# Routing weights divided once, the last block's maxima added by products from on-chip memory, and all slot tables replaced

## The diff under test

Three things change. The routing no longer divides the exponentials by their sum: the six largest are chosen from the exponentials themselves, and one division by (chosen sum + 1e-20 times the full sum) follows; three VectorE operations go, and two others absorb a multiplication. For batches 14 and 15 the maxima stay in on-chip memory: the score product has depth 96, and two further products of depth 8 and 256 columns each, with a constant matrix `pick` that selects a head's row, add the negated maxima to the same bank. The trip through DRAM is gone for these two batches only. And all slot tables are set anew.

```diff
-    return dict(top=..., keep_exp=at + 7, ..., take_v=at + 9, ...
+    return dict(top=..., keep_exp=at + 5, ..., take_v=at + 10, ...
-WKV_PLAN = wkv_plan(0, (9, 24), (12, 25), 48, (59, 63), 65, 69, 74)
-WKV_FIRST = wkv_plan(0, (9, 17), (14, 17), 40, (48, 49), 54, 57, 62)
+WKV_PLAN = wkv_plan(0, (12, 24), (12, 25), 48, (59, 63), 65, 69, 74)
+WKV_FIRST = wkv_plan(0, (8, 12), (13, 16), 39, (46, 47), 50, 55, 59)
-WKV_SLOTS = (FIRST_SLOT, 4, 80, 155, 230)
-ATTN_SLOTS = (83, 99, 158, 174, 192, 209, 232, 251, 267, 290, 307, 325, 348, 359, 382, 393)
+WKV_SLOTS = (FIRST_SLOT, 5, 80, 155, 230)
+ATTN_SLOTS = (83, 99, 158, 174, 194, 210, 234, 250, 267, 291, 308, 327, 348, 359, 382, 393)
-LAST_PLAN = plan_of(11, 1.0, 1, 6, 1.0, 3, 2, 6, 11, 8, 24)
-K_LOAD, K_HIGH, K_LOW, K_OUT, K_IN = -15, -12, -11, -10, -7
+LAST_PLAN = plan_of(11, 1.0, 1, 2, 1.25, 3, 2, 6, 7, 6, 18)
+K_LOAD, K_HIGH, K_LOW, K_OUT, K_IN = -23, -12, -11, -8, -2
-SPLIT_SLOTS = (-21, -19, -18, -16, -15, -14, -7, -4, -3, 1, 10, 14, 15, 18, 19, 25, 29, 35, 41, 42, 46, 47, 50, 52, 58)
+SPLIT_SLOTS = (-21, -20, -19, -17, -16, -15, -10, -5, -3, 1, 10, 14, 15, 16, 19, 25, 29, 34, 38, 41, 43, 45, 50, 51, 54)
+PICK_SLOT = 79
-MOE_FIRST = dict(pe=(0, 1, 2), dve=(1, 2), act=(0, 1), pool=(1,))
-X_LEAD = 9
+MOE_FIRST = dict(pe=(0, 1, 2), dve=(1, 2), act=(0,), pool=(0, 1))
+X_LEAD = 23
...
+        pick = arena[0:HEADS, 0:2 * FEAT].bitcast(F16).rearrange("k (h t) -> k h t", h=HEADS)
+        late_shift = [arena[0:HEADS, 2 * FEAT + i * P:2 * FEAT + (i + 1) * P].bitcast(F16) for i in range(BATCH - FIRST_LAST)]
...
-                if a == plan["shift"] + 1:
+                if a == plan["shift"] + 1 and m < FIRST_LAST:      # SyncE: the trip through DRAM
...
-                    if m >= 1:
+                    if 1 <= m < FIRST_LAST:
                         act.wait_ge(shift_out, 16 * m)
-                    nc.scalar.activation(shift[:, :], misc_ps[0:HEADS, 0:FEAT], ACT.Copy,
-                                         scale=-1.0 / SHIFT_UNIT).then_inc(misc_read, 1)
+                    dst = shift[:, :] if m < FIRST_LAST else late_shift[m - FIRST_LAST]
+                    nc.scalar.activation(dst, misc_ps[0:HEADS, 0:FEAT], ACT.Copy, scale=-1.0 / SHIFT_UNIT).then_inc(misc_read, 1)
...
-                    link(nc.vector.tensor_reduce(small[:, 0, 0:nb], ex[:, 0:nb, :], AX_X, ALU.add))
-                    link(nc.vector.reciprocal(small[:, 1, 0:nb], small[:, 0, 0:nb]))
-                    nc.vector.tensor_tensor(probs[:, 0:nb, 0:EXPERTS], ex[:, 0:nb, :],
-                                            small[:, 1, 0:nb].unsqueeze(2).to_broadcast([P, nb, EXPERTS]), ALU.mult).then_inc(probs_ready, 1)
+                    nc.vector.tensor_reduce(small[:, 0, 0:nb], probs[:, 0:nb, 0:EXPERTS], AX_X, ALU.add).then_inc(total_ready, 1)
...
-                    link(nc.vector.tensor_scalar(small[:, 2, 0:nb], small[:, 2, 0:nb], 1e-20, None, ALU.add))
+                    link(nc.vector.scalar_tensor_tensor(small[:, 2, 0:nb], small[:, 0, 0:nb], 1e-20, small[:, 2, 0:nb], ALU.mult, ALU.add))
                     link(nc.vector.reciprocal(small[:, 3, 0:nb], small[:, 2, 0:nb]))
-                    link(nc.vector.tensor_scalar(small[:, 3, 0:nb], small[:, 3, 0:nb], ROUTE_SCALE, None, ALU.mult))
-                    nc.vector.tensor_tensor(route[:, 0:nb, :], route[:, 0:nb, :],
-                                            small[:, 3, 0:nb].unsqueeze(2).to_broadcast([P, nb, EXPERTS]), ALU.mult).then_inc(route_set, 1)
+                    nc.vector.scalar_tensor_tensor(route[:, 0:nb, :], route[:, 0:nb, :], ROUTE_SCALE,
+                                                   small[:, 3, 0:nb].unsqueeze(2).to_broadcast([P, nb, EXPERTS]), ALU.mult,
+                                                   ALU.mult).then_inc(route_set, 1)
...
+                    depth = STACK + 2 if m < FIRST_LAST else STACK
+                    ins = nc.tensor.matmul(dst[:, :], ks[i][0:depth, p, st * P:(st + 1) * P], qz[i][0:depth, p, :], start=True,
+                                           stop=m < FIRST_LAST)
+                    if m >= FIRST_LAST:
+                        for half in range(2):
+                            ins = nc.tensor.matmul(dst[:, half * FEAT:(half + 1) * FEAT], pick[:, p + PAIRS * half, :], late_shift[m - FIRST_LAST],
+                                                   start=False, stop=half == 1)
```

More of the change, by code:

```diff
@@ L52, in half_steps @@
 def half_steps(at):
-    return dict(top=(at, at + 1, at + 3, at + 3), keep=at + 5, take=at + 5, own=at + 7, keep_exp=at + 7,
-                take_exp=at + 7, clamp=at + 9, own_exp=at + 9, den=at + 9, take_v=at + 9, now_v=at + 11, num=at + 12,
-                y_sum=at + 14, den_sum=at + 15, inverse=(at + 15, at + 17, at + 18, at + 19), y=at + 20,
+    return dict(top=(at, at + 1, at + 3, at + 3), keep=at + 5, take=at + 5, own=at + 7, keep_exp=at + 5,
+                take_exp=at + 7, clamp=at + 9, own_exp=at + 9, den=at + 9, take_v=at + 10, now_v=at + 11,
+                num=at + 12, y_sum=at + 14, den_sum=at + 15, inverse=(at + 15, at + 17, at + 18, at + 19), y=at + 20,
                 y_turn=at + 22)
@@ L273, in build @@
         lmax = sb("lmax", [P, BB])
-        ex = sb("ex", [P, BB, EXPERTS])
         small = sb("small", [P, 4, BB])
@@ L379, in build @@
         inverse_ready = sem("inverse_ready")
-        probs_ready = sem("probs_ready")
+        total_ready = sem("total_ready")
         top8_ready = sem("top8_ready")
@@ L422, in build @@
         qz_in = [sem(f"qz_in{i}") for i in range(QK)]
+        pick_set = sem("pick_set")
         shift_out = sem("shift_out")
@@ L718, in weights @@
                                          ACT.Copy).then_inc(w_hi_ready, 1)
+                if slot == PICK_SLOT:
+                    act.wait_ge(w_lo_ready, TILES)
+                    nc.scalar.activation(pick, eye_sb[0:HEADS, 0:HEADS].unsqueeze(2).to_broadcast([HEADS, HEADS, P]), ACT.Copy,
+                                         scale=SHIFT_UNIT).then_inc(pick_set, 1)
             def attention(m, a):
@@ L812, in wkv @@
                     act.wait_ge(misc_read, misc_no[("gate", n)])
-                    nc.scalar.activation(ex[:, 0:nb, :], lg[:, 0:nb, :], ACT.Exp, scale=1.0 / W_SCALE).then_inc(logits_exp, 1)
+                    if n >= 1:
+                        act.wait_ge(chosen_ready, n)
+                    nc.scalar.activation(probs[:, 0:nb, 0:EXPERTS], lg[:, 0:nb, :], ACT.Exp, scale=1.0 / W_SCALE).then_inc(logits_exp, 1)
                 if w == plan["route"]:
@@ L1057, in wkv @@
                     dve.wait_ge(logits_exp, n + 1)
-                    link(nc.vector.tensor_reduce(small[:, 0, 0:nb], ex[:, 0:nb, :], AX_X, ALU.add))
-                    link(nc.vector.reciprocal(small[:, 1, 0:nb], small[:, 0, 0:nb]))
-                    nc.vector.tensor_tensor(probs[:, 0:nb, 0:EXPERTS], ex[:, 0:nb, :],
-                                            small[:, 1, 0:nb].unsqueeze(2).to_broadcast([P, nb, EXPERTS]), ALU.mult).then_inc(probs_ready, 1)
+                    nc.vector.tensor_reduce(small[:, 0, 0:nb], probs[:, 0:nb, 0:EXPERTS], AX_X, ALU.add).then_inc(total_ready, 1)
                 if w == plan["top"]:
-                    dve.wait_ge(probs_ready, n + 1)
+                    dve.wait_ge(logits_exp, n + 1)
                     for b in range(nb):
@@ L1080, in wkv @@
                     dve.wait_ge(chosen_ready, n + 1)
-                    link(nc.vector.tensor_scalar(small[:, 2, 0:nb], small[:, 2, 0:nb], 1e-20, None, ALU.add))
+                    dve.wait_ge(total_ready, n + 1)
+                    link(nc.vector.scalar_tensor_tensor(small[:, 2, 0:nb], small[:, 0, 0:nb], 1e-20, small[:, 2, 0:nb], ALU.mult, ALU.add))
                     link(nc.vector.reciprocal(small[:, 3, 0:nb], small[:, 2, 0:nb]))
-                    link(nc.vector.tensor_scalar(small[:, 3, 0:nb], small[:, 3, 0:nb], ROUTE_SCALE, None, ALU.mult))
-                    nc.vector.tensor_tensor(route[:, 0:nb, :], route[:, 0:nb, :],
-                                            small[:, 3, 0:nb].unsqueeze(2).to_broadcast([P, nb, EXPERTS]), ALU.mult).then_inc(route_set, 1)
+                    nc.vector.scalar_tensor_tensor(route[:, 0:nb, :], route[:, 0:nb, :], ROUTE_SCALE,
+                                                   small[:, 3, 0:nb].unsqueeze(2).to_broadcast([P, nb, EXPERTS]), ALU.mult,
+                                                   ALU.mult).then_inc(route_set, 1)
             for i in range(QK):
@@ L1195, in attention @@
                     p, st = e // 2, e % 2
-                    if e == 0:
+                    if e == 0 and m < FIRST_LAST:
                         pe.wait_ge(shift_in, 32 * (m + 1))
+                    if e == 0 and m >= FIRST_LAST:
+                        pe.wait_ge(pick_set, 1)
+                        pe.wait_ge(misc_read, misc_no[("shift", m)])
                     score_free(("exp", m, e))
```

(6 more changed lines are left out.)

## The computation

```python
x = x + wkv(w, u, layernorm(x), ctx)            # recurrence over the 128 positions, per feature
h = layernorm(x)                                # mixture of 16 experts, inner 176, top 6
scores = softmax(h @ gate_w.T)
topk_w, topk_ids = top_k(scores, 6)
topk_w = topk_w / (topk_w.sum(-1) + 1e-20)
x = x + sum_e combine_e * swiglu(h, w13_e, w2_e) + swiglu(h, sw13, sw2)
q = layernorm(x)                                # attention, 8 heads over 128 rows, 256 keys
attn = softmax((q_h * s) @ (ctx_h * s)); x = x + attn @ ctx_h
out = (x @ weight) * scale                      # ball map of the layer below
x = x + out * tanh(|out|)/(|out| + eps), cut to norm 0.99
```

## Where the time went without the edit

| what | value |
|---|---|
| median of the timed runs | 702.23 us |
| the profiled execution's own time | 706.79 us |
| its span in the profile | 705.0 us |
| TensorE busy, whole span | 584.5 us (83%) |
| VectorE / ScalarE / GpSimd busy | 531.7 / 398.9 / 432.4 us |
| 0 to 60 us: TensorE / VectorE busy | 21.19 / 41.03 us |
| 60 to 105 us: TensorE / VectorE / GpSimd busy | 32.10 / 36.21 / 38.06 us of 45 |
| 150 to 570 us: TensorE busy | 393.2 us of 420 |
| 570 to 640 us: TensorE busy | 56.56 us of 70 |
| 640 to 705 us: TensorE / ScalarE / GpSimd busy | 42.2 / 35.5 / 28.4 us of 65 |
| granted TensorE clock, last 65 us | 0.50 to 0.55 of full |

### One profiled run, no edit

One profiled execution on the slowest core, in us unless ns is written; L12 is line 12 of the kernel. 1 busy time (PEld: TensorE's weight loads), 2 busy tenths in 40 slices (PEclk: granted clock), 3 DMA queues, 4 the chain that ended last, 5 costly groups with the idle time before them and its releaser, 6 DMA issues.

```text
span 705.0 us, 14532 instructions
## 1 busy us (share of the span) xinstructions
PE 584.5 (83%) x4988; PEld 381.8 (54%) x4988; DVE 531.7 (75%) x1218; ACT 398.9 (57%) x794; POOL 432.4 (61%) x461
## 2 busy tenths in 40 slices
PE   0176677999899999988999999899998889876774
PEld 0044456555456665645666656556666657653342
DVE  6774896768997587899968767898597766774644
ACT  3657466354456534446666575555674756657481
POOL 3657698446676434769565575675565657758341
PEclk9999689999999999999999999999999989995555
DMA  7454221342212314231312132314112222221000
GB/s 213 132 167 143 76 65 52 95 123 66 76 31 74 102 39 116 85 105 42 103 58 72 50 105 75 99 39 114 53 47 59 74 78 82 72 63 57 28 9 15
DMA packets 61433, 55.56 MB, mean 79 GB/s; under 512 B 8544, under 2 KB 49536, under 8 KB 61360
## 3 DMA queue, kind: packets, MB, share of 16 engines
q1 hardware_dynamic: 61360, 54.64, 26.5%
HBM read 48.12 MB, written 6.49 MB: 77 GB/s over the span
## 4 chain that ended last, share of the span: by engine, by line
PE 39%; DVE 24%; issue 13%; POOL 9%; ACT 8%; DMA 4%; SPq 2%; POOLq 0%; ACTq 0%; DVEq 0%
PE gate_ps L1124 11%; PE up_ps L1124 8%; POOL pr_lo L637 4%; DVE mx L909 4%; PE y_ps L1145 3%; PE y_ps L1147 3%; PE y_ps L1146 3%; DVE gate_ps L861 3%; PE av_ps L1220 2%; PE score_ps L1199 2%; DVE th L868 2%; PE score_ps L1184 2%; ACT pr L748 2%; PE misc_ps L1239 2%; ACT xn L784 2%
## 5 line engine op out<-in xcount | busy, mean ns | idle before, releaser
L602 POOL TENSOR_TENSOR h_lo<-hb,h_hi 128x512 f16<-128x512 f32 (+1 forms) x125 | 125.7, 1006 | 98.2 <-ACT h_hi L710 98.2
L637 POOL TENSOR_TENSOR pr_lo<-pr,pr_hi 128x512 f16<-128x512 f32 x120 | 139.1, 1164 | 34.5 <-ACT pr_hi L753 34.5
L702 ACT ACTIVATE th<-gate_ps 128x512 f32<-128x512 f32 (+1 forms) x125 | 63.4, 507 | 153.1 <-PE gate_ps L1124 124.8
L1145 PE MATMUL y_ps<-w_hi,h_hi 128*128 128x256 f16 x400 | 110.8, 277 | 3.6 <-POOL h_lo L602 3.6
L1147 PE MATMUL y_ps<-w_hi,h_lo 128*128 128x256 f16 x400 | 110.8, 277 | 0.0
L1146 PE MATMUL y_ps<-w_lo,h_hi 128*128 128x256 f16 x400 | 110.8, 277 | 0.0
L1124 PE MATMUL gate_ps<-xT_hi,w_hi 128*128 128x512 f16 (+1 forms) x250 | 86.6, 346 | 24.5 <-DVE th L868 21.7
L909 DVE TENSOR_REDUCE mx<-score_ps 128x2 f32<-128x512 f32 x112 | 76.6, 686 | 28.1 <-PE score_ps L1184 27.5
L861 DVE SCALAR_TENSOR_TENSOR gate_ps<-th,gate_ps 128x512 f32<-128x512 f32 (+1 forms) x110 | 63.8, 580 | 42.4 <-ACT th L702 42.0
L1124 PE MATMUL up_ps<-xT_hi,w_hi 128*128 128x512 f16 (+1 forms) x250 | 86.8, 347 | 5.0 <-DVE hb L880 4.6
L748 ACT ACTIVATE pr<-score_ps 128x512 f32<-128x512 f32 x128 | 75.2, 587 | 24.1 <-PE score_ps L1199 21.2
(11 more groups left out here) (174 smaller groups left out, 1308.8 us busy)
## 6 DMA issues: line engine op xcount, KB each, us to landing
cb<-c_scratch SPq DMA_DIRECT2D x24, 256.0 KB, 3.5
qz<-experts SPq DMA_DIRECT2D x13, 384.0 KB, 3.5
arena<-experts SPq DMA_DIRECT2D x12, 384.0 KB, 4.0
cb<-c_scratch SPq DMA_DIRECT2D x28, 128.0 KB, 3.2
ks<-k_scratch SPq DMA_DIRECT2D x96, 32.0 KB, 1.8
qz<-q_scratch SPq DMA_DIRECT2D x96, 32.0 KB, 1.9
cb<-c_scratch SPq DMA_DIRECT2D x12, 224.0 KB, 3.1
cb<-c_scratch SPq DMA_DIRECT2D x12, 192.0 KB, 2.7
```

The source lines that it names most:

```text
L602: nc.gpsimd.tensor_tensor(h_lo[t % (LAG + 1)][:, 0:tok], hb[t % 2][:, 0:tok], h_hi[t % (LAG + 1)][:, 0:tok], ALU.subtract).then_inc(h_lo_r ...
L637: nc.gpsimd.tensor_tensor(pr_lo[(8 * m + e) % 3][:, :], pr[e % 2][:, :], pr_hi[e % 4][:, :], ALU.subtract).then_inc(pr_lo_ready, 1)
L1145: nc.tensor.matmul(dst, rows_hi, w_hi[:, 2, j, :], start=(j == 0 and b % 2 == 0), stop=False, skip_group_check=True)
```

## Timing with the edit

Run time went down by 0.92%.

The changed kernel takes 695.9 us (median of six runs, 695.58 to 698.75), the kernel before 701.46 us beside it (six runs). The ratio is 0.9908, 95% interval 0.9888 to 0.9929: 6.5 us of 702 by the ratio. The profiled execution took 696.87 us with a span of 695.0 us. The one profiled before (706.79 us) was 5 us above its median, so the two spans differ by 10.0 us.

What follows compares the result with a forecast made beforehand. Bounds: TensorE in the middle (busy 393.2 of 420 us), a chain of waits at the end, a chain alternating between engines at the start. Sum: 702.2 - 5 (end) - 1.5 (start) = 695.7 us, likeliest 695.5, range 687 to 704.

Steps and rivals of the forecast that it cites:

- The tail: End of the kernel, batches 14 and 15: shorter waits before the first exponentials, minus extra TensorE products, 5 us net gain.
- up to 10: At the end: closing the gaps before batch 14's and 15's first exponentials frees up to 5.8 + 4.4 = 10 us.
- the third of 7 us: At the end: extra products cost TensorE 0.45 us per exponential, 7 us for 16, a third of it showing.
- The start: Block 0's routing loses operations of 1.2 and 1.6 us before the first routed tile; partly absorbed, 1.5 us net gain.
- The middle: From 150 to 570 us: TensorE nearly full, only 27 us of waits can change; left at 0, either sign open.
- The strongest way to the other side: Middle: TensorE waits 10 us more, the end gives only 3 back, 708 us; slower by over 0.5% had 0.12.

## Afterwards

### Why the total came out as forecast, by other terms than forecast

The forecast was 695.5 us, the time is 695.9 us, and the range 687 to 704 held it. Of the three terms of the sum, the largest had the wrong sign, the second was not there, and the gain came from where none was forecast. These errors cancelled, so the hit on the total is luck.

- **The tail: forecast 5 us less, measured 1 to 2 us more.** This is the step that failed. With the new tail alone the kernel took 1.0030 of the time before (2.1 us more). With everything new except the tail it took 0.9889, against 0.9908 with it (1.3 us less, within the intervals). The forecast had the waits right: the first exponentials now follow their maxima after 2.1 and 1.6 us, where it was 7.3 and 5.9 us. It was wrong on what they were worth and on what replaced them. During the two old waits of 7.3 and 5.9 us TensorE was busy 4.9 and 4.8 us with other work that had to be done (the last map of earlier batches, scores for batch 15's maxima, products with the values). With the 32 products left out, everything else new, the two stages between batch 14's maxima and batch 15's last normalisation took 29.9 us, against 32.2 us before: 2.3 us for the early start, not up to 10. And the products cost 4.1 us there, not the third of 7 us that was expected to show: a pair took 0.54 us in the chain of waits and not 0.45, and TensorE at a granted clock of 0.50 (1.2 GHz) was then busy 32.0 of 34.0 us. The forecast argued that no engine is full in the tail; that was read from the kernel before and no longer held in the one after.
- **The start: forecast 1.5 us less from a shorter routing of block 0.** That step failed as argued. With the new routing in block 0 alone the ratio was 1.0019. The operations of 1.2 and 1.6 us are not long by their work: others of the same size take 0.2 us. They wait while GpSimd splits weights (the one of 1.64 us ended 0.02 us after such a subtraction), and when one is left out the next one waits (1.7 us for the last operation of block 0's routing in the kernel with the new routing alone). The first routed product of block 0 came only 0.3 us earlier.
- **The middle: forecast 0, either sign open.** This is where the routing's gain came from. The new routing in all blocks, alone, gave 0.9947 (3.7 us, interval 2.5 to 5.0), and 2.2 us of it stand in its trace at two seams, where one block's last expert output is added. Just there a tiny operation of the routing stood in VectorE's queue in front of the product that makes an expert tile's input. At block 1's routing an addition on four numbers waited 2.18 us for a clearing write of GpSimd. With the two `tensor_scalar` operations in another form and none left out, the stretch from the routing's subtraction to block 0's last output shrank from 7.30 to 6.02 us, as with the new routing (6.01 us). At the last routing the same kernel left that stretch at 5.77 us (5.76 before), and the new routing, with an operation fewer, took 4.81 us.
- **The tables: no term of their own in the forecast.** On top of the new routing they gave 4.1 us (0.9947 to 0.9889, good to about 2 us by the two intervals), 2.8 us of it by block 0's end in the traces. The slots of attention did not carry it (0.9903 with the old ones), and block 0's plan and the splitting slots, put in without the others, cost 2.6 us (0.9984). The rest, the recurrence's plan, the order of expert and other work on ScalarE and GpSimd and the earlier loads, is what remains.

The main cause of the measured 6.5 us is thus, by the ratios, 3.7 us of routing in the later blocks and 4.1 us of tables, less 1 to 2 us that the new tail costs. Shown is the mechanism at two seams (a hold by GpSimd and its release, 1.3 and 1.0 us); that the rest of the 3.7 us are such holds is not shown, and the part of the tables is located, not explained.

The strongest way to the other side, TensorE waiting 10 us more in the middle, did not come about: from 150 to 570 us it was busy 395.0 us, against 393.2 before.

The holds fit a rule of the Trainium skill, page "SBUF — State Buffer", section "Who interferes with whom". It says that VectorE and GpSimd share one pair of ports of the on-chip memory, which an instruction holds to its end. By the same section a `tensor_scalar` can enter a mode that uses two ports and then contends with GpSimd; an operation with two inputs there meets only a GpSimd instruction that reads, not one that only writes. The traces agree. `tensor_scalar` took 2.18 and 1.50 us and ended 0.03 us after the clearing write. The other form, with two inputs, took 0.16 us in the middle of such a write. Beside a subtraction that reads they took 0.98 and 0.99 us and ended 0.02 us after it.

### What to carry to other kernels

Before pricing a small operation by its row, compare it with others of its size: 2.18 us for four numbers was a wait for a write of another engine, and it moved to the next operation (1.50 us) when this one was given another form. A wait that other work fills is worth little, and work put in its place can make its engine the new limit; add the new work to that engine's busy time in the stretch before counting the saved wait. Where a forecast hits, check its terms one by one all the same: here a term of 5 us had the wrong sign under a total that was 0.4 us off.

### What the runs showed of the hardware

- The form of a VectorE operation decides whether it waits for GpSimd. Beside a 1.80 us clearing write, `tensor_scalar` on 128x4 (2.18 and 1.50 us) ended 0.03 us after the write in two kernels, and `scalar_tensor_tensor` on the same tile took 0.16 us in the middle of it.
- Beside a reading GpSimd subtraction of 1.16 us, both forms took 0.98 and 0.99 us on 128x4 and ended about 0.02 us after it.
- The pair of products of depth 8 and 256 columns took 0.54 us at a granted clock of 0.50, as long as the pair of depth 96 and 256 columns right behind it (0.54 us). The shallow depth saved nothing visible.
